# Edge attention in two lanes of 64-target classes, with the score split into an absolute and a linear part

### What does this kernel compute?

```python
    xl = (x @ Wl).reshape(n, H, D)          # n = 1250, H = 4, D = 64
    xr = (x @ Wr).reshape(n, H, D)
    msg = xl[src] + xr[dst]                 # 20000 edges and a loop of each node
    act = jnp.where(msg > 0, msg, NEG_SLOPE * msg)
    e = jnp.einsum('ehd,hd->eh', act, att)
    m = jax.ops.segment_max(e, dst, num_segments=n)
    p = jnp.exp(e - m[dst])
    denom = jax.ops.segment_sum(p, dst, num_segments=n)
    alpha = p / (denom[dst] + 1e-16)
    out = jax.ops.segment_sum(alpha[..., None] * xl[src], dst, num_segments=n)
```

### What was edited?

Edges are sorted into 20 classes of 64 targets instead of 10 of 128, and a group holds two lanes of two slots, each lane with a class of its own. A spread of scores and a maximum then serve two slots, and the leaky unit times the attention row becomes 0.4 att |z| plus 0.6 att z; the part of the second term from the left side is gathered as four more columns with the node. The product with the attention row goes from GpSimd to VectorE, half of the values from ScalarE to VectorE. Each group stores its running state to DRAM, and the last stage gathers the state of each tile, the state carried from one lane to the other, and the loop's own share, and combines them. In `build_weights` GpSimd makes every fourth membership. There are 49 groups instead of 50.

```diff
-NG = 50
+NG = 49
+LANES = 2
+DEEP = 2
+LW = P // LANES
+NCLASS = -(-N // LW)
...
+            for n in range(EVERY - 1, NCHUNK, EVERY):
+                after(pool, chunks, 1 + n - RING + 1 if n >= RING else 0)
+                nc.gpsimd.tensor_scalar(member[:, n % RING, :], c.iota[:, 0:P], c.chunk_target[:, n:n + 1], None, ALU.is_equal
+                                        ).then_inc(other_members, 1)
...
-                nc.vector.tensor_scalar(member[:, n % RING, :], c.iota[:, 0:P], c.chunk_target[:, n:n + 1], None, ALU.is_equal)
+                if n % EVERY != EVERY - 1:
+                    nc.vector.tensor_scalar(member[:, n % RING, :], c.iota[:, 0:P], c.chunk_target[:, n:n + 1], None, ALU.is_equal)
...
+            link(v.tensor_tensor(edge_member, spread(lane_class[:], 1, NCLASS), spread(c.unit_number[0:EP, 0:NCLASS], 2, EJ), ALU.is_equal))
...
             columns(ROWS_AT, SCANS_AT)
             scan_classes(nc, dve, k, EP, edge_member, EJ)
             columns(SCANS_AT, PLACES_AT)
-            start_classes(nc, dve, other, k, EP, edge_member, EJ, 9)
-            columns(PLACES_AT, OWNERS_AT)
-            place_members(nc, dve, other, k, EP, edge_member, EJ)
-            other(v.tensor_scalar(bucket_i[:], k.position[:], P - 1, None, ALU.bitwise_and))
+            start_classes(nc, dve, other, k, EP, edge_member, EJ, 8)
+            columns(PLACES_AT, PLACES_AT + 10)
+            other(v.tensor_tensor(k.so_far[0:EP], k.so_far[0:EP], edge_member, ALU.mult))
+            columns(PLACES_AT + 10, OWNERS_AT)
...
+            other(v.tensor_tensor(chunk_over[:], spread(k.units_end[:], 1, NG), spread(chunk_index[:], 2, NCLASS), ALU.is_le))
+            other(v.tensor_reduce(chunk_class[:], chunk_over[:], AX.X, ALU.add))
+            v.tensor_scalar(chunk_class[:], chunk_class[:], float(NCLASS - 1), None, ALU.min).then_inc(classes_known, 1)
+            dve.wait_ge(classes_known, 1)
+            columns(OWNERS_AT + 10, PACKS_AT)
...
+            v.memset(c.reset[:, 0:1], -BIG)
+            other(v.tensor_tensor(c.reset[:, 1:NG], chunk_class[:, 1:NG], chunk_class[:, 0:NG - 1], ALU.is_equal))
+            other(v.tensor_scalar(c.reset[:, 1:NG], c.reset[:, 1:NG], -1.0, BIG, ALU.add, ALU.mult))
...
             for t in range(NT):
-                sp.wait_ge(sides_taken, t + 1)
-                sp.dma_start(left_rows[t * P:(t + 1) * P, :], both[:, t, 0:HD]).then_inc(stored, 16)
+                sp.wait_ge(parted, 5 * t + 5)
+                for l in range(LANES):
+                    for q in range(LANES):
+                        sp.dma_start(right_table[l * LW:(l + 1) * LW, LANES * t + q, :], right_parts[q * LW:(q + 1) * LW, t, :]
+                                     ).then_inc(spread_right, 16)
+                sp.wait_ge(scored, 7 * t + 2)
+                sp.dma_start(left_rows[t * P:(t + 1) * P, :], both[:, t, 0, :]).then_inc(stored, 16)
...
+                linear = both[:, bass.ds(t, 1), 0, HD:HL]
+                link(nc.vector.tensor_tensor(mine, left, c.att_linear[:].unsqueeze(1), ALU.mult))
+                link(nc.vector.tensor_reduce(linear, mine.rearrange("p t (h d) -> p t h d", h=NH), AX.X, ALU.add))
                 link(nc.vector.tensor_tensor(mine, left, right, ALU.add))
-                link(nc.vector.scalar_tensor_tensor(score[:, j, :], score[:, j, :], 0.2, score[:, j, :], ALU.mult, ALU.max))
+                link(nc.vector.scalar_tensor_tensor(score[:, j, :], score[:, j, :], -1.0, score[:, j, :], ALU.mult, ALU.max))
                 link(nc.vector.tensor_tensor(score[:, j, :], score[:, j, :], c.att_rows[:], ALU.mult))
                 link(nc.vector.tensor_reduce(best[:, bass.ds(t, 1), :], mine.rearrange("p t (h d) -> p t h d", h=NH), AX.X, ALU.add))
+                link(nc.vector.tensor_tensor(best[:, bass.ds(t, 1), :], best[:, bass.ds(t, 1), :], linear, ALU.add))
 
...
-def attend(nc, c, left_rows, both, right_parts, best, total):
...
+def attend(nc, c, left_rows, right_table, partial_rows):
...
+            def store(g, j, r):
+                sp.wait_ge(S.added, g + 1)
+                sp.dma_start(partial_rows[bass.ds(g * P, P), :], state[:, j, :]).then_inc(stored[j], 16)
...
                 after(pool, S.values, g - B + 1)
+                after(pool, S.last_values, g - B + 1)
...
-            def weigh(g, j, r):
-                pool.wait_ge(S.leaky, g + 1)
-                nc.gpsimd.tensor_tensor(weighted[:, j % B2, :, :], leaky[:, j % B2, :, :], spread(c.att_rows[:], 1, SLOTS),
-                                        ALU.mult).then_inc(S.weighted, 1)
...
-                pool.wait_ge(S.scored, g + 1)
+                pool.wait_ge(S.scored, 2 * g + 2)
...
-            pipeline(pool, NG, [(1, weigh), (4, gather), (1, part_scores)], unroll=B)
+            pipeline(pool, NG, [(2, part_scores), (4, gather)], unroll=B)
...
+            def prepare(g, j, r):
+
+                after(dve, S.sums, g - B + 1)
+                nc.vector.tensor_tensor(member[:, j, :, :], spread(c.iota[:, 0:LW], 1, SLOTS),
+                                        spread(c.edges[:, bass.ds(g * SLOTS, SLOTS), 1], 2, LW), ALU.is_equal).then_inc(S.members, 1)
+
+            def weigh(g, j, r):
+
+                dve.wait_ge(S.absolutes, g + 1)
+                nc.vector.tensor_tensor(weighted[:, j % B2, :, :], weighted[:, j % B2, :, :], spread(c.att_rows[:], 1, SLOTS), ALU.mult
+                                        ).then_inc(S.weighted, 1)
+
+            def score_edges(g, j, r):
+                dve.wait_ge(S.weighted, g + 1)
+                nc.vector.tensor_reduce(score[:, j, :], weighted[:, j % B2, :, :].rearrange("p k (h d) -> p (k h) d", h=NH),
+                                        AX.X, ALU.add).then_inc(S.scored, 1)
+
+            def add_linear(g, j, r):
+                dve.wait_ge(S.scored, 2 * g + 1)
+                nc.vector.tensor_tensor(score[:, j, :].rearrange("p (k h) -> p k h", h=NH),
+                                        score[:, j, :].rearrange("p (k h) -> p k h", h=NH), left[:, j, :, HD:HL], ALU.add
+                                        ).then_inc(S.scored, 1)
 
             def max_of_slot(k):
                 def work(g, j, r):
-                    dve.wait_ge(S.spread, SLOTS * g + k + 1)
-                    nc.vector.tensor_reduce(slot_best[:, j, :, k], spread_ps[:, k % 2, :, :], AX.X, ALU.max
-                                            ).then_inc(S.slot_maxed, 1)
...
-            def leak(g, j, r):
-
-                dve.wait_ge(S.positives, g + 1)
-                after(dve, S.weighted, g - B2 + 1)
-                nc.vector.scalar_tensor_tensor(leaky[:, j % B2, :, :], z_ps[:], 0.2, weighted[:, j % B2, :, :], ALU.mult, ALU.add
-                                               ).then_inc(S.leaky, 1)
...
+                reset = c.reset[:, bass.ds(g, 1)]
+                old = none_yet[:] if isinstance(g, int) and g == 0 else bests(j - 1)
+                new, rest = bests(j), best_rest[:, j, :]
+                dve.wait_ge(S.slot_maxed, DEEP * g + DEEP)
+                step(nc.vector.tensor_tensor(group_best[:, j, :], slot_best[:, j, :, 0], slot_best[:, j, :, 1], ALU.max))
+                after(dve, stored[j], r * 16)
+                step(nc.vector.scalar_tensor_tensor(new, old, reset, group_best[:, j, :], ALU.add, ALU.max))
+                nc.vector.scalar_tensor_tensor(fade[:, j, :], old, reset, new, ALU.add, ALU.subtract).then_inc(S.best_step, 1)
...
+            def make_last_values(g, j, r):
+                dve.wait_ge(S.exps, g + 1)
+                for k in range(SLOTS - 2, SLOTS):
+                    ins = nc.vector.tensor_tensor(value[:, j % B2, k, :, 0:HW], left[:, j, k, 0:HD].rearrange("p (h d) -> p h d", h=NH),
+                                                  spread(value[:, j % B2, k, :, HW], 2, HW), ALU.mult)
+                ins.then_inc(S.last_values, 1)
...
+                    group_sum = sum_ps[:, h * HW1:(h + 1) * HW1]
+                    if isinstance(g, int) and g == 0:
+                        ins = nc.vector.tensor_scalar(totals(j)[:, h, :], group_sum, 1.0, None, ALU.mult)
+                    else:
+                        ins = nc.vector.scalar_tensor_tensor(totals(j)[:, h, :], totals(j - 1)[:, h, :], fade[:, j, h:h + 1],
+                                                             group_sum, ALU.mult, ALU.add)
...
+            nc.vector.memset(lane_member[:], 0.0).then_inc(S.lanes_cleared, 1)
+            dve.wait_ge(S.none_ready, 1)
+            pipeline(dve, NG, [(-2, make_last_values), (0, max_of_slot(0)), (2, weigh), (0, max_of_slot(1)), (-1, lower),
+                               (2, score_edges), (0, raise_best), (2, add_linear), (-2, accumulate), (4, prepare)], unroll=B)
...
+            def take_absolute(g, j, r):
+                act.wait_ge(S.messages, g + 1)
+
+                after(act, S.scored, 2 * (g - B2) + 1)
+                nc.scalar.activation(weighted[:, j % B2, :, :], z_ps[:], ACT.Abs).then_inc(S.absolutes, 1)
...
```

(137 more changed lines are left out.)

252 lines of the change are left out of this document (150 added, 102 removed).

### What does the profiler show before the change?

How to read it: one execution, slowest core, us unless ns; L and a number is a source line. 1 busy time by engine, 2 the same in 40 slices (tenths; PEclk the granted TensorE clock), 3 DMA queues, 4 the chain that set the end, 5 groups by cost and what they waited for, 6 DMA issues and landing times. The chain is left out here.

```text
span 1788.3 us, 24877 instructions
## 1 busy us (share of the span) xinstructions
PE 1534.7 (86%) x6846; PEld 904.4 (51%) x6847; DVE 1172.4 (66%) x3005; ACT 572.0 (32%) x1641; POOL 669.0 (37%) x824
## 2 busy tenths in 40 slices
PE   1599898999947999999975749999999999679997
PEld 1354576455533444444434535666666666345554
DVE  8699899498550111111115848888889889388995
ACT  5966320011111000000002125666666667311110
POOL 4000000211022566666304347777777776000000
PEclk9999999999957999999997979999999999799999
DMA  8000000421037666666113112211222143200001
GB/s 329 1 1 1 1 1 1 162 52 51 25 130 279 214 213 213 213 213 216 33 61 101 60 56 57 58 57 56 59 51 55 59 57 38 121 1 19 29 24 44
DMA packets 61184, 152.37 MB, mean 85 GB/s; under 512 B 15737, under 2 KB 26992, under 8 KB 60982
## 3 DMA queue, kind: packets, MB, share of 16 engines
q0 software_dynamic: 22960, 58.07, 12.1%
q1 hardware_dynamic: 23718, 71.25, 11.0%
q10 hardware_dynamic: 14432, 22.16, 3.6%
HBM read 116.83 MB, written 34.43 MB: 85 GB/s over the span
## 5 line engine op out<-in xcount | busy, mean ns | idle before, releaser
L1098 PE MATMUL hidden_ps<-ixing_and_expert_weights,token_turned 128*128 x544 | 238.9, 597 | 0.4 <-issue 0.4
L1421 POOL DMA_INDIRECT left_of_edge<-left_rows,gather_index x200 | 192.4, 962 | 86.6 <-issue 47.2
L1057 POOL DMA_INDIRECT edge_rows<-edge_row,source_i x160 | 189.1, 1182 | 48.8 <-issue 48.8
L1524 ACT ACTIVATE edge_value<-left_of_edge,edge_value 128x64 f32<-128x64 f32 x800 | 195.8, 336 | 0.1
L1172 DVE TENSOR_TENSOR expert_hidden<-hidden_ps,expert_bias 128x512 f32<-128x512 f32 x17 | 11.8, 691 | 260.2 <-PE hidden_ps L1098 260.2
L1098 PEld LDWEIGHTS hidden_ps<-ixing_and_expert_weights,token_turned 128*128 128x128 f32 x544 | 102.9, 192 | 124.5 <-issue 124.5
L896 PE MATMUL node_product<-mix,ixing_and_expert_weights 128*128 128x512 f32 x320 | 138.9, 592 | 1.9 <-PEq L99 1.9
L1456 DVE TENSOR_REDUCE slot_best<-score_spread_ps 128x4 f32<-128x512 f32 x200 | 136.7, 685 | 4.5 <-PE score_spread_ps L1581 4.2
L606 PE MATMUL chunk_fields<-high_one_hot,low_one_hot 125*128 125x440 f32 x320 | 122.4, 542 | 2.0 <-DVE high_one_hot L687 1.5
L1596 PE MATMUL message_ps<-left_of_edge,ident 128*128 128x256 f32 x400 | 122.7, 389 | 0.0
L1118 PE MATMUL result_ps<-expert_weight,hidden_turned 128*128 x272 | 119.6, 593 | 1.6 <-DVE hidden_turned L1185 1.6
(11 more groups left out here) (347 smaller groups left out, 2691.8 us busy)
## 6 DMA issues: line engine op xcount, KB each, us to landing
ixing_and_expert_weights<-in_L_ffn_w SPq DMA_DIRECT2D x8, 4096.0 KB, 16.8
expert_weight<-in_L_ffn_w POOLq DMA_DIRECT2D x8, 2048.0 KB, 8.8
token_rows<-zeros SPq DMA_DIRECT2D x17, 512.0 KB, 7.2
slot_token<-token_rows ACTq DMA_DIRECT2D x17, 512.0 KB, 3.7
expert_rows<-expert_result ACTq DMA_DIRECT2D x17, 512.0 KB, 2.7
x_nodes<-in_x SPq DMA_DIRECT2D x9, 512.0 KB, 7.9
out<-x_nodes SPq DMA_DIRECT2D x9, 512.0 KB
expert_bias<-in_L_ffn_b SPq DMA_DIRECT2D x8, 512.0 KB, 18.3
```

Source lines behind the costliest of these rows:

```text
L1057: pool.indirect_dma_start(out=edge_rows, in_=c.edge_row[:, j, :], in_offset=None, out_offset=bass.IndirectOffsetOnAxis(ap=c.edge_address[: ...
L1098: ins = pe.matmul(hidden_ps[:, j, cols], token_turned[:, j, k, :], weight1[:, buffer, k, cols], start=(k == 0), stop=(k == KT - 1))
L1421: pool.indirect_dma_start(out=left[:, j, k, :], out_offset=None, in_=left_rows, in_offset=bass.IndirectOffsetOnAxis(ap=index[:, j, k:k + 1 ...
L1524: ins = nc.scalar.mul(value[:, j % B2, k, h, 0:HW], left[:, j, k, h * HW:(h + 1) * HW], value[:, j % B2, k, h, HW:HW1])
```

### How long did it take before?

| stretch of the span, us | PE busy | DVE busy | ACT busy | POOL busy |
|---|---|---|---|---|
| 50 to 165, sorting and chunk fields (`prepare`) | 98.96 | 96.77 | 86.83 | 3.12 |
| 175 to 325, mostly `build_weights` | 132.83 | 132.08 | 29.03 | 3.38 |
| 985 to 1030, `attention_inputs` | 34.69 | 38.57 | 8.78 | 14.37 |
| 1160 to 1300, `attend` | 132.66 | 123.69 | 95.23 | 107.92 |
| 1545 to 1570, start of the last stage | 12.27 | 5.45 | 0.74 | 1.76 |

### What did the forecast say?

The prediction took the attention loop to be bound by stage order through the gathers, 9.1 us a round. Its terms, -12 (loop) - 12 + 6 + 12 + 2 + 12, gave +8 us; it forecast 1796 us, range 1768 to 1816.

### What happened to the run time?

Slower: a run takes 5.9% more time than it did.

With the change the kernel took 1897.19 us (median of 4 executions, 1894.2 to 1898.4) against 1791.75 us before: a ratio of 1.0587, interval 1.0574 to 1.0599. The profiled execution has a span of 1892.4 us, 104.1 us more than before.

| stretch | before, us | after, us | difference |
|---|---|---|---|
| chunk fields, first to last (sorting) | 128.6 | 146.0 | +17.4 |
| to the first product of the weight building | 5.7 | 5.7 | 0.0 |
| weight building, first to last product | 113.3 | 108.3 | -5.0 |
| to the first side product (mixing, routing, experts) | 647.8 | 647.0 | -0.8 |
| side products, first to last (projection) | 74.6 | 83.9 | +9.3 |

A forecast was written before the change was run, and what follows sets the result against it.

The forecast's parts named there:

- the costs outside it: Outside the attention loop: weight building -12 us, sorting +6, projection +12, ahead of the loop +2, start of the last stage +12.
- the gathers' ring: Attention loop: closed chain from messages through VectorE's scores, parting and gathers back to messages, about 18.2 us for two rounds.
- +8 us on 1791: Whole kernel: sum of the forecast gains and costs, -12 - 12 + 6 + 12 + 2 + 12, on the slower side.
- 9.1 us a round, set by the gathers: Attention loop: waiting through parting and gathers keeps 49 rounds at 9.1 us, against 50 of 9.15: 12 us less.
- the ring through the values: Attention loop: messages, absolute value, values, sums, messages; binds at about 8.4 us a round if the gathers land in time.
- the lucky case: Attention loop: gathers land in time, about 8.4 us a round, kernel 1765 us; chance of faster by over 0.2%: 0.38.
- Sorting for twice the classes: Sorting, before the weight building: twice the classes fill VectorE's idle time, costing 6 us.
- Weight building: Before the loop: 55 memberships of 0.272 us leave VectorE, saving at most 15 us, likely 12.
- Projection and entry of the loop: Three more linked operations for each of ten projection tiles cost 12 us; 2 us more come ahead of the loop.
- Start of the last stage: After the loop: ten gathers at about 1.25 us precede the first mean, itself grown to five GpSimd operations; costs 12 us.

### Why was the prediction right on the side and wrong on the size?

**Main cause.** The change made the kernel 5.9% slower mainly because of the order of the stages in the attention loop, not their work. Of the 104.1 us, 61.0 stand in the loop; the other 43.1 are work and waits outside it. In the loop two rings of waits (closed chains of stages, each waiting for the one before) each take over 10 us a round, where a round took 9.3 us on the mean before. The first runs through ScalarE, which since the change must take the absolute value of new messages before it makes the values and the membership copy of other groups; TensorE can't sum, and so can't start the next messages, until those are done. The second runs through GpSimd: it parts the scores (splits them into bf16 pieces), which VectorE has ready late in its round, before it issues the gathers. With ScalarE's old order alone the kernel took 1881.13 us, with GpSimd gathering ahead of the parting alone 1885.38 us, with both 1774.74 us, 1.05% faster than before the change. Each ring hid the other.

**Slower (forecast on the slower side, 1796 us): the side was right, in part by luck.** The loop was forecast 12 us shorter and came out 61.0 us longer; the costs outside it, forecast at 20 us net, were 43.1. With the loop as forecast the kernel would still have come out about 31 us slower, an estimate by difference, and above the range. The size, 105 us instead of 5, lay far above the range of 1768 to 1816 us. Two slips of the sums change nothing of that: the terms of the gathers' ring add up to 18.0 us and not 18.2, and +8 us on 1791 gives 1799 and not 1796.

**"9.1 us a round, set by the gathers": wrong in which ring binds, and in size.** The loop took 10.8 us a round. The order of stages was named as what keeps the gain back, and that held: with other orders the same work took 8.5 us. But the sum of the ring through the values was short. The prediction wrote it as messages, absolute value, values, sums, messages, 8.4 us, and used it as the lucky case. Three members were left out that stand between values and sums: ScalarE's membership copy, its turn on TensorE, and the load of the two classes on TensorE's queue, 1.25 us in which TensorE stood still. In a round of 10.55 us of the trace the members it named take 8.56 us, the three left out 1.99. The class load was shown to be a member by moving it ahead of the turn: with GpSimd gathering first in both, it brought a round from 10.7 to 8.9 us.

**The gathers' ring was also mis-sized.** It was put at 18.2 us for two rounds. With ScalarE's ring cut the loop ran at 20.9 us for two. In one stretch of that run (22.54 us for two rounds), the messages took 4.68 us instead of 3.3, the four gathers 5.30 us from first to last instead of 3.8, and 4.21 us passed from the start of the last gather to the messages instead of 2.8; the stages on ScalarE and VectorE, 6.06 us, were as forecast. Why the gathers stretched stays open.

**TensorE's clock was left out.** The granted clock fell from 0.96 to 0.81 in the same stretch of the loop (1160 to 1300 us). In that loop TensorE stood still for 1.83 us ahead of the turn and for 1.25 us ahead of the sums in each round, then ran slowly. From 1160 to 1460 us the messages, counted to the absolute value, took 4.45 us on the mean against 3.33 before; a round of 10.55 us has messages of 3.72 us, one of 12.07 us has 5.25. Of that long stage, in the kernel after:

```profile
1360.55 0.82 PE L1722 MATMUL message_ps<-right_table,lane_member_turned 128*128 x3
...
1362.02 0.85 PE L1722 MATMUL message_ps<-right_table,lane_member_turned 128*128 x3
...
1365.80 1.02 ACT L1644 ACTIVATE weighted_message<-message_ps 128x1024 f32<-128x1024 f32 x1 [4.88 <-PE message_ps L1724]
```

One slot of messages takes 1.47 us there and 0.76 us (1351.16 to 1351.92) in the round before. The Trainium skill, page "TensorE: Matmul & The Clock Gate", Part 1, says that the array runs at 2.4 GHz or half of it, depending on how busy it has been; the two durations, a factor of 1.9, agree. The clock alone is not the cause: with only the class load moved it stayed at 0.81, and the loop was 16.5 us shorter; of the 2.6 us a round that both orders gave back from 1160 to 1460 us, about 1.0 is shorter messages and sums (4.45 to 3.99 and 1.84 to 1.30 us). But it is a large part of the price: with messages of 3.3 us and sums of 1.1 us the first ring would take about 9.2 us, an estimate from these rows. No run held the clock up with the order as changed, so its share is not shown apart.

**Outside the loop:**
- Sorting for twice the classes was put at 6 us and cost 17.4. VectorE's idle time was to take the work up, and did not: its busy time from 50 us to the last chunk field grew by 17.7 us (from 120.43 us of 147.5 to 138.11 of 164.9). The work comes in long pieces, the reduction over the classes alone 5.64 us (2.94 before), and TensorE's idle time ahead of the chunk fields grew from 2.0 to 15.4 us, as these two rows of the kernel after show (50 to 218 us, and the page). That the pieces outlast the columns made ready ahead was not tried by a run.

```profile
L748 DVE TENSOR_REDUCE edge_position_f<-ixing_and_expert_weights 125x160 f32<-125x3200 f32 x1 | 5.6, 5636 | 0.0
```

```profile
L645 PE MATMUL chunk_fields<-high_one_hot,low_one_hot 125*128 125x440 f32 x320 | 126.7, 555 | 15.4 <-ACT high_one_hot L580 13.6
```

- Weight building: 12 us less were expected, 5.0 came. VectorE stayed the limit, and its instructions grew beside GpSimd's: memberships from 269 to 293 ns, one-hots from 396 to 413 ns. On 165 and 220 instructions that is 4.0 + 3.7 = 7.7 us of the 15 saved. That GpSimd's traffic causes it was not tried apart.
- Projection and entry of the loop: 12 + 2 us expected, 9.3 + 3.7 = 13.0 measured.
- Start of the last stage: 12 us expected, 16.9 measured. The ten gathers go ahead of the first mean as expected; what was missed is that they land late, and that ScalarE takes the exponentials of all ten states ahead of the first mean. Timeline of the kernel after:

```profile
1636.09 0.99 POOL L1876 DMA_INDIRECT final_state<-lane_states,final_place  x1 [0.61 <-POOL last_minus_half L1872]
1636.60 0.58 SPq L2040 DMA_DIRECT2D up_weight<-in_L_gnn_W_up  x1
...
1645.92 0.17 DVE L1908 TENSOR_TENSOR top_score<-final_state,self_best 128x8 f32<-128x8 f32 x1 [7.51 <-DMA final_state<-lane_states,final_place]
...
1648.49 0.62 POOL L1889 TENSOR_TENSOR attention_mean<-final_state,source_share 128x256 f32<-128x256 f32 x1 [0.17 <-DVE source_share L1923]
...
1652.24 0.66 PE L1990 MATMUL attention_product<-ident,attention_mean 128*128 128x128 f32 x2 [21.04 <-POOL attention_mean L1893]
...
1655.51 0.19 DVE L1908 TENSOR_TENSOR top_score<-final_state,self_best 128x32 f32<-128x32 f32 x1 [6.87 <-DMA final_state<-lane_states,final_place]
...
1656.39 0.28 ACT L1977 ACTIVATE source_share<-source_share 128x96 f32<-128x96 f32 x1 [9.46 <-DVE source_share L1912]
1656.58 0.35 ACT L1960 COPY attention_turned<-attention_product 128x256 f32<-128x256 f32 x1
...
1656.99 5.90 PE L1998 MATMUL attention_product<-up_weight,attention_turned 128*128 128x512 f32 x8 [4.09 <-ACT attention_turned L1960]
```

These gathers took 8.8 us (median) to land, against 2.9 us in the loop, beside the weight loads issued at the same time; that the loads cause it was not tried. For the first mean that costs almost nothing, since GpSimd issues gathers until 1648.33 and starts it at 1648.49. The last eight states, used at 1655.51, hold up ScalarE: it copies the first turned mean at 1656.58, 3.7 us after TensorE finished it, and TensorE waits 4.09 us.

### What carries over to other kernels?

Where several engines run fixed lists of stages, list for each engine what stands ahead of a stage in its list, waits and register loads included, and add up every closed ring before judging a cut of work; a ring is longer than its data dependences by all that stands in between. When two rings are of nearly the same length, curing one shows little: with ScalarE's order, GpSimd's order or the class load alone 12 to 23 us came back, with the first two together 122 us. Take the early, independent stage (gathers, values) ahead of the one that waits for this round's result.

### What did the runs show of the hardware that was not expected?

- Sums into 64 of 128 output columns run overlapped. Eight matmuls of 260 columns took 2.02 us before with 128 targets; with 64 they took 1.10 us, though one still lasts 383 ns (median, in both; 641 ns in the slowly clocked loop of the kernel after). Before, they start 0.22 us apart; with 64 they start in pairs, about 0.04 us apart in a pair and 0.22 us from pair to pair. The Trainium skill, page "TensorEngine Tiling (Array Packing)", Overview, gives up to 2x for a dimension of 64 or less; 2.02 / 1.10 = 1.8 agrees. The first number is the loop of the kernel before (line below), the second that of the changed kernel with GpSimd gathering first and the class load ahead of the turn:

```profile
1293.18 2.02 PE L1619 MATMUL edge_sum_ps<-edge_value,edge_member 128*128 128x260 f32 x8
```

- Loading two class numbers from one packed word left TensorE idle for 1.25 us ahead of the sums (0.9 us with ScalarE's old order); the single load before left 0.26 us.
- GpSimd took 0.968 us for a membership of 128x128 that VectorE made in 0.293 us beside it.
